# Attention: a step's value transposes move into the next slot, directly ahead of the scores

## The diff under test

The four transposes of `cv` into T leave the end of slot f. They stand in the next slot behind the two q/k projections, directly ahead of the scores of the same step, with the same two waits (s_cv, s_osq). `normed_values` on ScalarE moves with them, from between the copies c1 and c2 to behind c2. The last step gets its transposes ahead of its scores, after the loop.

```diff
+                def turn_values(st):
+                    pe.wait_ge(s_cv, st.s * TAPS + TAPS)
+                    until(pe, s_osq, st.s)
+                    turn_tiles(T, cv, s_vt)
...
                     if l1:
+                        turn_values(l1)
                         score(l1)
...
                     turn_tiles(S1, squares[0], s_nrm)
                     if l2:
                         out_projection(l2, (2, 3))
-                    pe.wait_ge(s_cv, f.s * TAPS + TAPS)
-                    until(pe, s_osq, f.s)
-                    turn_tiles(T, cv, s_vt)
...
                 out_projection(before_last, (0, 1))
+                turn_values(last_step)
                 score(last_step)
...
                     act.activation(c1, A, ACT.Copy, scale=weight(f, 0, TAPS)).then_inc(s_tap, 1)
-                    if l1:
-                        normed_values(l1)
...
                     act.activation(c2, B, ACT.Copy, scale=weight(f, 1, TAPS)).then_inc(s_tap, 1)
+                    if l1:
+                        normed_values(l1)
```

## The computation

```python
q = _causal_dwconv(_silu(x @ Wq), conv_q_w)      # 4 taps; k and v alike, z = x @ Wz, a = x @ Wa, b = x @ Wb
q = q * cos + rot_half(q) * sin                  # k alike; 16 heads of 128
q = q / jnp.maximum(jnp.linalg.norm(q, axis=-1, keepdims=True), 1e-12)
...
for s in range(K):                               # K = 4 lags
    attn = jnp.einsum('bshd,bshd->bsh', q, k_s) * scale
    gate = jax.nn.sigmoid(a_s * b)
    out = out + (attn * gate)[..., None] * v_s
rms = jax.lax.rsqrt(jnp.mean(out * out, axis=-1, keepdims=True) + EPS_NORM)
out = out * rms * norm_w * _silu(z)
return out @ Wout
```

## The kernel as it stood

| | before |
|---|---|
| median of 3 runs | 3005.43 us (3004.82 to 3006.68) |
| profiled execution, its time | 3006.57 us |
| its span | 3004.8 us |
| busy over the span | PE 98%, PEld 82%, DVE 60%, ACT 41%, POOL 38% |
| 1600 to 1700 us (attention) | PE 100.00, PEld 83.74, DVE 97.22, ACT 62.98, POOL 43.02 us; granted clock 1.00 |
| one slot, from the first A product (1603.94) to that of the next slot (1620.93) | 16.99 us |
| two 128x512 products back to back (1604.26, 1604.49) | start 0.23 us apart |
| PE's waits on others, 1200 to 2000 us | none over 1.7 us in total |

### Its profile

One profiled execution on the slowest core, in us unless ns is written; L12 is line 12 of the kernel. 1 busy time (PEld: TensorE's weight loads), 2 busy tenths in 40 slices (PEclk: granted clock), 3 DMA queues, 4 the chain that ended last, 5 costly groups with the idle time before them and its releaser, 6 DMA issues. The chain is left out here.

```text
span 3004.8 us, 38116 instructions
## 1 busy us (share of the span) xinstructions
PE 2953.7 (98%) x13984; PEld 2454.5 (82%) x13984; DVE 1812.8 (60%) x2581; ACT 1225.4 (41%) x2623; POOL 1140.3 (38%) x781
## 2 busy tenths in 40 slices
PE   7999999999999999999999999999999999999998
PEld 6787888888878888888888888788888888888887
DVE  6788533333589999999999999842222222222224
ACT  5555221221256666666666666731211121211212
POOL 5787332222234444444444444622322222232222
PEclk9999999999999999999999999999999999999999
DMA  3000110000132222222222222210010000010001
GB/s 131 1 22 22 45 43 22 21 22 7 45 94 63 71 60 70 61 66 65 60 74 74 70 61 68 84 63 22 22 42 22 21 22 22 21 39 25 1 1 56
DMA packets 61899, 135.39 MB, mean 45 GB/s; under 512 B 9233, under 2 KB 9617, under 8 KB 60561
## 3 DMA queue, kind: packets, MB, share of 16 engines
q1 hardware_dynamic: 61712, 132.95, 14.6%
HBM read 90.71 MB, written 8.65 MB: 33 GB/s over the span
## 5 line engine op out<-in xcount | busy, mean ns | idle before, releaser
L686 POOL TENSOR_TENSOR ffn_in_lo<-ffn_inner,ffn_in_hi 128x512 fp32r<-128x512 f32 x192 | 249.6, 1300 | 1079.2 <-ACT ffn_in_hi L682 1079.2
L682 ACT ACTIVATE ffn_in_hi<-ffn_inner 128x512 fp32r<-128x512 f32 x192 | 121.4, 632 | 533.9 <-DVE ffn_inner L698 355.4
L44 PE MATMUL S<-xT_hi,ffn_w_hi 128*128 128x512 f32 x768 | 299.2, 390 | 0.0
L46 PE MATMUL S<-xT_hi,ffn_w_lo 128*128 128x512 f32 x768 | 298.9, 389 | 0.0
L45 PE MATMUL S<-xT_lo,ffn_w_hi 128*128 128x512 f32 x768 | 298.8, 389 | 0.0
L698 DVE TENSOR_TENSOR ffn_inner<-B,ffn_gated 128x512 f32<-128x512 f32 x64 | 44.2, 691 | 296.4 <-PE B L46 275.9
L698 DVE TENSOR_TENSOR ffn_inner<-S,ffn_gated 128x512 f32<-128x512 f32 x64 | 44.2, 691 | 290.7 <-PE S L46 284.2
L1819 POOL TENSOR_TENSOR lag_rnorm<-lag_norm,minus_half 128x8 f32<-128x8 f32 x64 | 105.4, 1647 | 298.4 <-DVE lag_norm L2076 298.4
L44 PE MATMUL B<-xT_hi,lag_w_hi 128*128 128x512 f32 x512 | 206.3, 403 | 0.5 <-DVE lag_c L1870 0.5
L44 PE MATMUL A<-xT_hi,lag_w_hi 128*128 128x512 f32 x512 | 206.0, 402 | 0.0
L46 PE MATMUL A<-xT_hi,lag_w_lo 128*128 128x512 f32 x512 | 200.6, 392 | 0.0
(11 more groups left out here) (425 smaller groups left out, 8064.0 us busy)
## 6 DMA issues: line engine op xcount, KB each, us to landing
lag_raw<-in_head_weights SPq DMA_DIRECT2D x64, 256.0 KB, 4.5
lag_b_row<-lag_b_scratch SPq DMA_DIRECT2D x64, 256.0 KB, 3.3
lag_rot_q<-lag_r SPq DMA_DIRECT2D x128, 128.0 KB, 2.3
lag_rot_k<-lag_r SPq DMA_DIRECT2D x128, 128.0 KB, 2.4
ffn_raw<-in_expert_gate SPq DMA_DIRECT2D x16, 512.0 KB, 3.6
ffn_raw<-in_expert_up SPq DMA_DIRECT2D x16, 512.0 KB, 4.5
ffn_raw<-in_expert_down SPq DMA_DIRECT2D x16, 512.0 KB, 5.4
ffn_raw<-in_dense_gate SPq DMA_DIRECT2D x8, 512.0 KB, 3.6
```

Of the source, the lines that this page charges most:

```text
L44: pe.matmul(out, lh, rh, start=first and k == 0, stop=False)
L46: done = pe.matmul(out, ll, rh, start=False, stop=last and k == n - 1)
L682: act.activation(self.in_hi[t % 2][:, f, :], self.inner[f], ACT.Copy).then_inc(self.s_hhi, 1)
L686: pool.tensor_tensor(self.in_lo[t % 2][:, f, :], self.inner[f], f32(self.in_hi[t % 2][:, f, :]), ALU.subtract).then_inc(self.s_hlo, 1)
```

## Forecast, written ahead of the run

TensorE was taken as the bound, busy 100.00 of 100 us. Saving 0.55 - 0.35 = 0.20 us a slot, 12.6 us over 63 slots, less a quarter, gave about 9.5 us: 2996 us, range 2991 to 3004 us.

## Measured

About level: a run takes 0.13% less time than it did.

| | before | after |
|---|---|---|
| median of 22 runs each | 3006.6 us | 3001.94 us |
| ratio after / before | | 0.9987 (0.9981 to 0.9993) |
| span of the profiled execution | 3004.8 us | 2999.4 us |
| first mix of the attention to the last | 850.74 to 1919.82: 1069.08 us | 848.73 to 1913.46: 1064.73 us |
| mean slot, third mix to the 61st (58 slots) | 16.973 us | 16.932 us |

The account below looks back on a forecast made before the run.

Parts of the forecast that it names:

- A lone turn costs 0.55 us: On TensorE at the old place, between two runs of 128x512 products: the value turn alone costs about 0.55 us.
- Beside the scores it costs 0.35 us: On TensorE at the new place: beside the fp32 scores the turn costs 0.35 us, saving 0.20 us a slot.
- A quarter is lost to z projections that wait for the c2 taps: At the z projection, 0.13 us of slack behind VectorE's last c2 tap: a quarter lost, 0.15 us a slot left.
- ScalarE's move is harmless: ScalarE idles 2.7 us before the v projection ends; the moved values are ready about 2 us ahead of the mix.
- VectorE follows closely with 97.22 of 100 us: In the attention slots VectorE is nearly full; if its chain became the bound at once, the time is about 3012 us.
- issues without a listed wait: In the attention slots TensorE, busy 100.00 of 100 us at full clock, has no listed wait and is the bound.

## Looking back

### Why the direction and the range held, and the size did not

The forecast was 2996 us (2991 to 3004), 9.5 us or 0.3% faster, with 0.70 on a gain of over 0.2%. Measured were 3001.94 us against 3006.6 us, a ratio of 0.9987 (0.9981 to 0.9993): 0.13%, 4.7 us. That is inside the range, but in the case that had been given 0.25 (within 0.2%). In part the range held by luck: the mean gain of the steady slots, 0.041 us in each of 63 slots (a slot is one step of the pipeline, from mix to mix), is 2.6 us and would alone have given 3004.0 us, its very edge; the rest came from slots at the ends that the forecast had not looked at.

**The main cause.** In its old place the value turn waited for ScalarE to square the tile in bank T, and in its new place it doesn't. Before, the turn started 0.15 us behind the end of the last square; the last product ahead of it and the turn lay 0.30 us apart instead of 0.23; and the second slot shows a wait of 1.30 us on ScalarE by name. After, the turn comes some 5.5 us behind the squares, 0.23 us behind the product ahead of it, and the second slot is 1.5 us shorter. With the turn in a third place, alone between the two q/k projections, the wait is gone as well. In its trace 3.15 of the 4.35 us between first and last mix are gained: 1.5 us in the second slot (15.57 us) and half of the steady gain (16.953 us; 16.973 before, 16.932 after). The other half is the neighbour's. Its time, 3003.05 us against 3004.99 beside it, 0.9991 (0.9982 to 1.0), is too close to both to decide. With the turn in its old place and ScalarE squaring earlier, the gap ahead of the turn and the slot shrank (16.945 us), and the turn still started 0.14 us behind the last square. With ScalarE's half of the change alone, the turn in its old place, the time stays at 3005.15 us against 3005.67.

**"A lone turn costs 0.55 us": right.** Taking it away from its old place shortened the blocks around it by 4.749 - 4.216 = 0.53 us. About 0.05 us of this was the wait: alone between the two projections, where it waits for nothing, the turn costs 0.488 us.

**"Beside the scores it costs 0.35 us": wrong, and this is the step that failed.** It costs 0.465 us (2.735 against 2.270 us for the scores and the products behind them, with and without it; 0.455 without one stall of 0.57 us in a single slot of that trace). The 0.35 us was the distance from the start of the squares' turn to the start of the product behind. That product starts almost on top of the last transpose and pays for it afterwards: 0.32 us to its successor instead of 0.23. For the lone turn I had counted this slow first product, and for the new place not, though four transposes take 0.43 us (1603.93 to 1604.36) there as elsewhere. The saving of TensorE is 0.53 - 0.465 = 0.07 us a slot and not 0.20; times 63 slots that is 4 us and not 12.6. Of the 0.07, the neighbour gives 0.02 (0.488 us for the turn alone between the projections, 0.465 beside the scores), the rest is the wait. The forecast had said that the wait would go too, but gave it no term of its own: its whole 0.20 us came from the new neighbour.

**"A quarter is lost to z projections that wait for the c2 taps": the mechanism was right, the part somewhat larger.** The time from mix to z grew from 0.831 to 0.854 us, and of 0.07 us a slot 0.041 were left: over a third was lost. I had read 0.13 us of slack in one slot; before the change 35 of 63 z projections already started within 0.12 us of the end of the last tap, after it 44. With the third tap moved ahead of another VectorE product one was left in each kernel, mix to z was 0.817 us in both, and the changed kernel took 2999.4 us (slot 16.907), the kernel before 3004.3 us (16.958). The traces show it; the times alone don't separate these runs from those without the move.

**"ScalarE's move is harmless": right, and it is more than that.** Without it, with TensorE's half alone, the kernel took 3012.42 us, 0.26% slower than before. ScalarE then stood waiting for the turn with c2 still to do, VectorE waited 48.3 us in 960 for c2, and mix to z rose to 1.015 us. With it the values are ready 2.9 us ahead of the mix.

**"VectorE follows closely with 97.22 of 100 us": as a reading of the row right, as a measure of its load too high.** One product of VectorE, which in nearly every slot starts 0.1 us behind one of GpSimd, is drawn 1.74 us long; in the kernel with TensorE's half alone it starts ahead of GpSimd's and is drawn 0.68 us. VectorE is then busy 91.04 of 100 us, with the same instructions a slot. What holds the z projections is the order in which the c2 taps come, not the sum of VectorE's work.

**What I left out.** The slots at the ends are no copies of the steady ones. The second one alone gave 1.5 us, about a third of the result, and behind the last mix 1.0 us was lost: from there to the first product of the expert weights it is 6.08 us instead of 5.08. The four kernels that have the turn in a later place all show 6.08 to 6.09 us there; what makes it longer stays open.

That TensorE "issues without a listed wait" was a poor ground: the list of PE's waits held none of the turn in the steady slots, and it waited in each. Only the weight loads showed it: 0.31 us idle ahead of the turn, 57 times in 960 us, with no engine named. The Trainium skill, Perfetto Trace Analysis, section "Tensor Engine Instruction (MATMUL, LD_WEIGHTS)", says that a matmul's reported end is estimated from its size. The trace agrees: the product ahead of the turn is drawn to 1603.65 us, past the start of the turn at 1603.56, although the turn had been held up.

### What to carry to other kernels

On a queue that is always "busy", read waits from the distance between starts, and hold them against the end of whatever releases the semaphore: 0.30 us where 0.23 is usual, 0.15 us behind another engine's last instruction, is a wait. Price a block that moves by what appears and disappears up to the second instruction behind it, in the old place and the new one by the same measure. And look through all slots for slack, not in one: one said 0.13 us, and 35 of 63 had less. Last, before calling an engine nearly full, see whether one of its instructions is drawn longer than its twin: 1.74 us against 0.68 here, 1.06 us a slot that the other order of the two starts gave back.

### What the hardware showed that I had not expected

- Transposes pipeline much closer than their length says. One 128x128 fp32 transpose is recorded with 0.27 us, but four take 0.43 us from start to start, 0.11 us each. The Trainium skill, TensorE: Matmul & The Clock Gate, section "Part 4: PE-mode transpose", has about 275 ns for a bf16 one in a kernel; the recorded length here agrees, the pace is 0.11 us.
- The product behind an fp32 block has a late successor (0.32 us) but an early start of its own, so that the change of kind costs little: the lone turn is 0.353 us to the next start, and 0.488 us in all against 0.43 for its four transposes.
- Two products of the same form, one on VectorE and one on GpSimd, that start within 0.1 us of each other: the one that starts second is the long one, but for a slot with 0.01 us between them. VectorE's takes 1.74 us behind GpSimd's 1.30, or 0.68 us ahead of GpSimd's 1.80. Which of the two comes first was changed here only along with other things.
